# The second expert stage's weights loaded in two steps, ahead of the first combine rows

**Profile.** The page is one execution under the profiler, slowest core; times in us unless marked ns, Lnnn a source line. Parts: engine busy times, 40 slices in busy tenths (PEclk is TensorE's granted clock), DMA queues, the critical chain, the costliest instruction groups (busy, mean ns, idle before and its releaser), DMA issues.

```text
span 258.7 us, 5579 instructions; the slowest of 8 cores (255.8 to 258.7 us)
## 1 busy us (share of the span) xinstructions
PE 241.7 (93%) x2000; PEld 195.3 (75%) x2000; DVE 191.6 (74%) x683; ACT 106.9 (41%) x246; POOL 109.3 (42%) x164
## 2 busy tenths in 40 slices
PE   7899999999999999999999999999999998798891
PEld 7536767899759998688988798888975786486571
DVE  6683689888889478985797987756668669655865
ACT  2377743713146323454114542244515651466050
POOL 6455305674205955085423464480026613601511
PEclk9999999999999999999999999999999999679998
DMA  6996001998077100159205000000000000000001
GB/s 132 269 337 217 4 0 67 210 307 301 2 121 182 29 0 1 38 185 280 101 3 154 11 3 0 1 3 3 3 0 1 1 3 0 1 3 0 1 13 30
DMA packets 6667, 19.51 MB, mean 75 GB/s; under 512 B 1664, under 2 KB 2608, under 8 KB 6256
## 3 DMA queue, kind: packets, MB, share of 16 engines
q1 hardware_dynamic: 6640, 19.16, 26.6%
HBM read 18.81 MB, written 0.34 MB: 74 GB/s over the span
## 4 chain that ended last, share of the span: by engine, by line
PE 77%; DVE 9%; ACT 6%; issue 4%; DMA 2%; POOL 1%; POOLq 0%; DVEq 0%; SPq 0%; ACTq 0%
PE ps L1701 14%; PE ps L1727 13%; PE ps L1702 12%; PE ps L929 3%; PE ps L912 3%; PE ps L752 3%; PE ps L920 3%; DMA X<-in_x 2%; PE ps L2100 1%; PE ps L1142 1%; PE ps L2196 1%; PE ps L2218 1%; PE ps L2110 1%; DVE work L1830 1%; PE ps L1391 1%
## 5 line engine op out<-in xcount | busy, mean ns | idle before, releaser
L1810 POOL TENSOR_TENSOR work<-work 128x256 f32<-128x256 f32 x64 | 45.5, 730 | 51.6 <-DVE work L1830 26.1
L1774 ACT ACTIVATE work<-ps 128x256 f32<-128x256 f32 x88 | 33.1, 383 | 60.9 <-PE ps L1702 60.7
L1823 DVE SCALAR_TENSOR_TENSOR work<-work,ps 128x256 f32<-128x256 f32 x88 | 36.5, 414 | 18.0 <-ACT work L1774 17.6
L1727 PE MATMUL ps<-raw,work 128*128 128x128 f32 x352 | 47.4, 276 | 0.0
L1727 PEld LDWEIGHTS ps<-raw,work 128*128 128x128 f32 x352 | 45.0, 192 | 1.8
L1701 PE MATMUL ps<-yT_expert,raw 128*128 128x256 f32 x144 | 45.0, 394 | 0.8 <-ACT vd L1343 0.6
L1702 PE MATMUL ps<-yT_expert,raw 128*128 128x256 f32 x144 | 42.8, 379 | 0.0
L1830 DVE SCALAR_TENSOR_TENSOR work<-work,ps 128x256 f32<-128x256 f32 x88 | 36.6, 416 | 1.8
L1702 PEld LDWEIGHTS ps<-yT_expert,raw 128*128 128x128 f32 x144 | 27.4, 190 | 3.7
L1701 PEld LDWEIGHTS ps<-yT_expert,raw 128*128 128x128 f32 x144 | 22.9, 190 | 7.8 <-DVE work L1830 4.5
L684 POOL TENSOR_TENSOR raw<-raw,minus_half 128x2 f32<-128x2 f32 (+3 forms) x11 | 8.8, 804 | 31.5 <-DVE raw L716 20.5
(11 more groups left out here) (287 smaller groups left out, 445.3 us busy)
## 6 DMA issues: line engine op xcount, KB each, us to landing
work<-c_scratch SPq DMA_DIRECT2D x24, 256.0 KB, 6.2
raw<-in_experts SPq DMA_DIRECT2D x3, 1152.0 KB, 15.6
raw<-in_experts SPq DMA_DIRECT2D x4, 768.0 KB, 10.5
raw<-in_experts SPq DMA_DIRECT2D x2, 960.0 KB, 12.8
w_x<-in_w_x SPq DMA_DIRECT2D x1, 896.0 KB, 17.9
w_c<-in_w_c SPq DMA_DIRECT2D x1, 576.0 KB, 6.8
raw<-in_experts_up SPq DMA_DIRECT2D x1, 512.0 KB, 10.1
raw<-in_experts_down SPq DMA_DIRECT2D x1, 512.0 KB, 11.1
```

What stands on the lines that cost most here:

```text
L1727: last = nc.tensor.matmul(d_bank[:, i * P:(i + 1) * P], prod[:, i * P:(i + 1) * P], weight(K, p, j, 2), start=False, stop=j == J - 1 and i ...
L1774: act.activation(V.th[n % 3], K.bank[up_bank(p, g, j)][:, 0:GC], ACT.Tanh, scale=0.5).then_inc(K.th_ready.sem, 1)
L1810: pool.tensor_tensor(prod, prod, V.c[:, r, :], ALU.mult).then_inc(K.hid_made.sem, 1)
L1823: dve.scalar_tensor_tensor(out=V.gate[n % 2], in0=V.th[n % 3], scalar=1.0, in1=bank[:, 0:GC], op0=ALU.add, op1=ALU.mult).then_inc(K.gate_m ...
```

**Timings so far.**

| what | value |
|---|---|
| time, median of 3 runs | 260.57 us (260.51 to 260.61) |
| the profiled execution: time, and span of its slowest core | 260.53 us, 258.7 us |
| TensorE, matmuls busy | 241.7 us (93%) |
| VectorE, ScalarE, GpSimd busy | 191.6, 106.9, 109.3 us |
| moved by DMA | 19.51 MB |
| mask, 16 KB, issued at 8.2 us behind 3.9 MB of weights: issue to landing | 16.5 us |
| F1's three pieces, 1,152 KB each: issue to landing, median | 15.6 us |
| transposes of the A3 keys (L1330) on TensorE | 36.47 to 36.91 us |
| in the chain of waits, by engine | PE 77%, DVE 9%, ACT 6%, issue 4%, DMA 2% |

**Reference program.**

```
y  = layernorm(x)
cw = combine_weights(router(y))            # tokens x experts, zero but for the chosen ones
out = shared(y)
for e in experts:
    h = silu(y @ gate[e]) * (y @ up[e])
    out += (h * cw[:, e]) @ down[e]
x = x + tanh(g) * out
```

**Change tried.**

`load_experts` takes a range of pieces. Pieces 1 and 2 of F1 are issued right behind the mask, with no wait. Piece 0 (chunks 0 to 5, which holds the place of the A3 keys) is issued after the wait for `k3T_psum`, and that wait now stands ahead of the first combine rows' store and load instead of behind them.

```diff
-    def load_experts(p):
+    def load_experts(p, first=0, last=None):
 
         J, n = CHUNKS[p], PIECES[p]
-        for i in range(n):
+        for i in range(n)[first:last]:
             lo, hi = (x * J // n * 3 * P for x in (i, i + 1))
             sp.dma_start(K.raw[p][:, lo:hi], A[f"experts_{p}"][:, lo:hi]).then_inc(K.experts_loaded[p], 16)
...
             .then_inc(K.mask_loaded, 16)
+    load_experts(F1, first=1)
+    sp.wait_ge(K.k3T_psum, 1)
+    load_experts(F1, last=1)
     spread_weights(nc, sp, K, F0, 0)
-    sp.wait_ge(K.k3T_psum, 1)
-    load_experts(F1)
     spread_weights(nc, sp, K, F0, 1)
```

**Forecast.** TensorE, busy 241.7 of 258.7 us, was taken to bound the kernel, its work unchanged. Rows 1.7 us late, less 1.0 us relief, stayed within GpSimd's slack: nothing or a few tenths lost, 260.7 us, range 260.0 to 261.5.

**Outcome.** The edit hardly moved the run time (+0.44%).

The changed kernel takes 261.13 us (median of 20 executions, beside 260.4 us for the kernel before): a ratio of 1.0044, 95% interval 1.0026 to 1.0061, or 1.15 us lost (the two medians lie 0.73 us apart). Measured again on another occasion it is 1.0045 (1.0026 to 1.0063). The profiled execution took 261.08 us; its slowest core, core 6, has a span of 259.2 us.

The account below looks back on a forecast made before the run.

Parts of the forecast that it names:

- The likeliest case of the prediction: Whole kernel: 260.7 us, within 0.2% of before, chance 0.50; nothing or a few tenths lost.
- F1's weights hold up nothing, so their earlier arrival gains nothing.: F1 weights, issued at 46.23 us before: F1 begins tens of microseconds after they arrive, so earlier arrival gains nothing by itself.
- Nothing ahead of the early pieces in the queue is held up.: Pieces 1 and 2 fall where DMA is idle; transfers ahead are not held up if the queue is served in order.
- The store waits behind piece 0.: Combine rows' store, ready at 38.71 us, waits behind piece 0, out at about 37 us and landed at about 42.4.
- The loads then start 1.5 to 2 us late, 1.7 in the sum.: Eight broadcast loads of combine rows start near 42.8 us instead of 41.14; the sum counts 1.7 us.
- The second piece of rows comes sooner, worth 1 us.: Second piece of combine rows no longer shares DMA engines with F1's weights: a relief of perhaps 1 us.
- The nine scalings end 0.3 us before the norm step.: GpSimd: nine scalings end at 55.3 us (54.6 + 1.7 - 1.0), 0.3 us before the norm step needs it.
- The norm step behind the nine scalings is the only way to the path.: GpSimd's norm step at 55.72 us, with 1.13 us to spare before it, is the only place where the delay was counted.
- The strongest way to slower: No relief: scalings end at 56.3 us, norm step 0.7 us late, kernel 261.3 us; slower overall had chance 0.30.

**Why the prediction was right and wrong.**

The main cause of the measured loss is the first 1,152 KB piece of the second expert stage's weights ("piece 0"), put ahead of the store and broadcast load of the first combine rows. With that piece alone put back behind the rows, the kernel took 0.9993 (0.9972 to 1.0014) of the time before; with that piece alone moved ahead, 1.0060 (1.0034 to 1.0086); the whole change took 1.0044 (1.0026 to 1.0061).

The likeliest case of the prediction, 260.7 us or no change within 0.2%, is wrong: the kernel lost 0.44%. The measured 261.13 us lies inside the range of 260.0 to 261.5 us, and slower had been given 0.30. Two things are spoken of throughout. "The norm step" is GpSimd's step in the norm of the second token group, which stands behind nine scalings of combine rows. "The stretch" is the time from the issue of the rows' store to GpSimd's norm step after that one, near 69 us. Step by step:

- *F1's weights hold up nothing, so their earlier arrival gains nothing.* Right. With two of the three pieces early and the third in its old place, no gain is measured (the 0.9993 above).
- *Nothing ahead of the early pieces in the queue is held up.* Right for all that was waited for; the mask alone landed 16.9 us after its issue instead of 16.2, means of the 8 cores. The store of the rows was issued 38.25 us into the span after and 38.67 us before, means of the 8 cores, and the first stage's four weight pieces landed 10.1 us after issue (median, slowest core) where it had been 10.5.
- *The store waits behind piece 0.* Right. It landed at 43.35 us on the slowest core, once piece 0 had passed. The Trainium skill, "DMA: Bandwidth & Descriptors", section "Queues, rings and completion order", says that on each of the DMA engines the descriptors of a queue are consumed in ring order; the trace agrees, with 4.92 us from the store's issue to that of the loads instead of 2.43.
- *The loads then start 1.5 to 2 us late, 1.7 in the sum.* This is the term that failed. From the store's issue to the first scaling it took 11.76 us on the slowest core after and 8.47 us before: 3.3 us more. The loads were issued 2.5 us later, and then took 0.8 us longer to bring the first rows. The estimate had piece 0 move at 359 GB/s and land 5.4 us after it goes out. Issued at 36.68 us, it moved at 275 GB/s over 38 to 42 us and was not through at 42, and the small store behind it needed until 43.35 us, 6.7 us after the issue of the piece. On four of the eight cores the loads were only about 1.4 us late, a little less than foreseen, and the stretch was at most 0.42 us longer there than the mean of before; but the time is that of the slowest core.
- *The second piece of rows comes sooner, worth 1 us.* Right in size on the slowest core: the nine scalings ended 18.0 us after the store's issue instead of 15.9, so 2.1 of the 3.3 us were left. On average of the eight cores it was 0.64 us, 1.36 left of 2.00.
- *The nine scalings end 0.3 us before the norm step.* Wrong in consequence of the term above: 2.1 us late against 1.13 us of slack. The norm step ran 18.11 us after the store's issue instead of 17.01, 1.10 us late.
- *The norm step behind the nine scalings is the only way to the path.* Missed: there are two more. TensorE itself waits for the first scaled product, 0.37 us on the slowest core, and the attention product behind it comes 0.64 us late. And VectorE, which makes the norm's input from that product, takes longer beside running scalings. On the slowest core the step that adds the attention product took 0.88 us instead of 0.75, and the last step of the input began 0.76 us late (17.52 us after the store's issue instead of 16.76) and took 0.51 us instead of 0.17, ending 0.02 us after the ninth scaling. So 0.76 of the 1.10 us were already in the input; the nine scalings alone would have held the norm step for all 1.10. On those cores whose loads came over 4.5 us after the store, the norm step put behind eight scalings instead of nine brought the stretch from 31.43 us (31.02 in the second measurement of the change) to 30.69; the mean of before is 30.25. With the norm step behind six scalings and TensorE's first scaled product moved behind the last attention product, moving the transfers added 0.04 us to the stretch on average. But those two edits cost 0.61 us of it by themselves (and 0.49% of the kernel's time), so how the whole loss divides among the three ways is not shown.

The strongest way to slower that was named, a norm step 0.7 us late and 261.3 us, comes close to the measured 261.13 us, but by luck: the relief came, and the delay was larger. The 1.10 us at the norm step are still there at the next one (31.61 us after the store's issue against 30.52 us on the slowest core of before), and they are nearly the 1.15 us of the end.

**What to carry to other kernels.**

A large transfer that nothing waits for is not free where it stands ahead of a small one on the same queue: count its whole time, from the start of its movement to the landing of the small one behind it, on the slowest core and not on the typical one, and compare with the slack of whoever waits. Where a store is loaded back, the loads are not issued until it has landed, so that its whole delay passes on to them, here 2.5 us. To find that slack, follow the late data to every consumer in the order of each engine; here one consumer had 1.1 us and the other, TensorE's fixed order, about 2.8 us (the first scaled row done at 47.9 us, wanted at 50.7), less than the 3.3 us of delay. Look also at what now runs beside the late work: here VectorE's steps on the path grew by up to 0.5 us once the scalings had moved beside them.

**What the runs showed of the hardware.**

- The same 1,152 KB ahead of the same 16 KB stores gave 3.8 to 3.9 us from the issue of the stores to that of the loads on four cores and 4.8 to 5.1 us on the other four; without it, it was 2.42 to 2.44 us on all eight. Measured again it was 3.97 to 5.44 us, without a clear gap. Which cores are late differs from one execution to the next (cores 0, 3, 4 and 6 in one, cores 1, 2 and 7 most in another). In the first, read in steps of 0.25 us, the DMA engines began to move the piece at 37.0 to 37.25 us on the four early cores and had moved piece and stores by 41.25 to 41.75 us; on the late cores it was 37.5 to 38.5 and 42.5 to 43.0 us, with the piece issued at 36.2 to 36.7 us on all. What decides it stays open.
- With nothing but that piece moved ahead, store to loads took 3.8 to 5.8 us, and the first scaling started up to 11.6 us after the store.
- Between the landing of a store at 43.35 us and the first movement of the loads issued at 43.37 us, the DMA engines of the core moved nothing up to 45 us; nothing but these loads was issued in that time.
- A step of VectorE that adds the attention product to the activations (128x128, float32) took 0.34 to 0.35 us on all eight cores of a kernel in which no scaling of GpSimd ran beside it, and up to 0.92 us where one did. The 128x2 step at the end of the norm's input took 0.17 us without a scaling beside it and 0.51 to 0.52 us on the four late cores of the change, and ended there 0.02 to 0.03 us after the last scaling. No run takes the scalings away on their own, so what the two engines wait for in each other is not shown.
